# Eight-core decoder of two layers: stage ends with centred rows, residuals added by TensorE, and L0 and L1 ends in another order

## The chip, the cores and the metric

The kernel runs on all 8 cores of one Trainium2 chip, one launch, with no exchange between cores. The metric is the device time in microseconds (us) of the slowest core. Engines are named as in the profile: PE is TensorE (PEld its weight loads), DVE is VectorE, ACT is ScalarE, POOL is GpSimd, SP is SyncE, which issues the DMAs. "L174" is line 174 of the kernel before.

## The reference, cut to what matters

Six sublayers, each followed by a residual add and a layer norm without learned scale, on x of 4 x 256 x 512 in float32:

```python
x = layernorm(x + L0_attn(x))         # a0: causal self-attention, 32 heads of 16, one K/V head
x = layernorm(x + L0_xattn(x, ctx))   # x0: attention to 64 context rows, RMS-normed q and k
x = layernorm(x + L0_ffn(x))          # f0: base + top 2 of 8 experts of rank 16
x = layernorm(x + L1_attn(x))         # a1: causal self-attention, 32 heads of 128, 4 K/V heads
x = layernorm(x + L1_xattn(x, ctx))   # x1: attention to context and own rows
x = layernorm(x + L1_ffn(x))          # f1: base + experts over a learned threshold

def layernorm(x): m, v = mean(x), var(x); return (x - m) / sqrt(v + 1e-5)

def L0_ffn(x):                        # f0
    p = softmax(x @ W_gate.T); top_p, top_i = top_k(p, 2); route = one_hot(top_i) * top_p / sum(top_p)
    return x @ W_base.T + b_base + ((x @ A) * route) @ B

def L1_ffn(x):                        # f1
    adapted = softmax(x @ W_gate.T) - 0.125 * sigmoid(x @ W_thr + b_thr)
    w = adapted * (adapted >= 0); w = w / where(sum(w) == 0, 1, sum(w))
    return x @ W_base.T + b_base + 2 * ((x @ A) * w) @ B
```

## The kernel before

**Work and tiles.** Two cores share one of the 4 batches: both compute a0, x0, f0 and a1 for all its 256 rows (two tiles of 128 rows, `k.acc`), and each computes x1 and f1 for one tile (`k.own`). Products with weights are made in three float32r passes: `products` (L54) multiplies high by high, high by low and low by high parts. So each weight chunk (128 x 512) and each activation is split in two: ACT makes the high part by a copy (`split_high`, L160; `Norm.high`, L256), POOL the low part of weights by a subtraction (`split_low`, L174), DVE the low part of activations (`Norm.low`, L235).

**The weight stream.** `Stream` fetches batches of 4 chunks (1 MB) with SP into six raw buffers. Before SP fetches into a buffer again, it waits until the batch that lay there is wholly split (POOL's semaphore), so a late split on POOL delays the fetch six batches on: the split of x0_q1 gates that of x0_q2. The order of splits is written out by hand in each stage's ACT and POOL program.

**Stage ends.** The rows of a sublayer's output stand in PSUM (`YB`). `output` (one in each stage, L574 in a0, L1959 in x1) adds them on DVE to the rows in SBUF. `Norm.moments` (L220 bn_stats, L222 bn_aggr, L224 variance plus eps), `Norm.inverse_roots` on POOL (L242, power of -0.5) and `Norm.normalise` (L228, DVE) follow; then PE transposes the normalised rows (`Norm.transpose`, L249, four fp32 products of 128 columns), ACT and DVE split them, and the next stage's products begin. `boundary` runs this for two tiles one after the other.

**Mixtures (f0, f1).** `mixture` computes the expert head and gate (`head`, 144 columns), the base product in the bank `YB` (which starts with the bias as a product of one row with `bh`, `bl`), then the routing on DVE (`top_two` for f0, `over_threshold` for f1, a chain of small dependent operations), then raises the weighted expert outputs (`raise_weighted`, L1416: a transpose) and adds them with `up`. `spin` issues idle 512-column products that nobody reads.

**Steps.** x0 runs 8 groups of four heads; a1 and x1 run 16 steps of two heads, in which step p makes scores of p, queries of p + 2, `transpose` of the probabilities p - 1, `attend` (values) p - 2 and `project` p - 3. POOL multiplies the probabilities by the inverse sums (L1828 in x1) between its splits of the next weights; `ahead` says which. In x1 the split weights are x1_o (output weights, four chunks for two steps) and at the end f1_w (base weights of f1), whose splits all follow the last step. In x0 the first operations are context products (`context`, L797, 12 of them ahead of the first transposes), which need no rows of x.

Of the kernel before, what the change touches and what calls it, by code (L numbers as in the profile page):

```python
# [22 lines left out]
P = 128  # L23
# [16 lines left out]
Programs = namedtuple("Programs", "sync gpsimd scalar vector tensor output finish begun context_keys",  # L40
                      defaults=(None, None, None))

# [22 lines left out]
class Core:  # L65
    pass

# [134 lines left out]
class Norm:  # L202
# [3 lines left out]
    def __init__(self, ctx, k, tag, rows, tiles, banks):  # L206
        self.k, self.rows, self.tiles, self.banks = k, rows, tiles, banks
        self.rows_done = None
# [5 lines left out]
        self.m = semaphores(k, tag, "stats aggr var rstd normed tr hi lo")  # L214

    def moments(self, dve, t):
        nc, m = self.k.nc, self.m
        if self.rows_done is not None:
            dve.wait_ge(self.rows_done, t + 1)
        nc.vector.bn_stats(self.stats[:, t], self.rows[:, t]).then_inc(m.stats, 1)  # L220
# [3 lines left out]
        nc.vector.tensor_scalar(self.ve[:, t:t + 1], self.mv[:, t, 1:2], EPS, None, ALU.add).then_inc(m.var, 1)  # L224

    def normalise(self, dve, t):
        dve.wait_ge(self.m.rstd, t + 1)
        self.k.nc.vector.tensor_scalar(self.rows[:, t], self.rows[:, t], self.mv[:, t, 0:1], self.rs[:, t:t + 1],  # L228
                                       ALU.subtract, ALU.mult).then_inc(self.m.normed, 1)
# [8 lines left out]
    def inverse_roots(self, pool):  # L238
        k = self.k
        for t in range(self.tiles):  # L240
            pool.wait_ge(self.m.var, t + 1)
            k.nc.gpsimd.tensor_tensor(self.rs[:, t:t + 1], self.ve[:, t:t + 1], k.half[:], ALU.pow).then_inc(  # L242
                self.m.rstd, 1)
# [34 lines left out]
def boundary(dve, before, norm):  # L278

    before.output(dve, 0)  # L280
# [4 lines left out]
    before.output(dve, 1)  # L285
# [15 lines left out]
def l0_self_attention(own, k, a):  # L301
# [11 lines left out]
    def sb(name, shape, dt=F):  # L313
# [30 lines left out]
                   "max_done exp_done inv_done p_done t_ready out_act out_dve o_ready o_hi o_lo y_ready y_done bias_done")  # L344
# [169 lines left out]
    def vector(dve):  # L514
# [26 lines left out]
        for u in range(UB + 8):  # L541
# [18 lines left out]
            if u >= 8 and (u - 8) % UN in (1, UN - 1):  # L560
                c, qt = (u - 8) // UN, (u - 8) % UN // 4
                dve.wait_ge(m.o_hi, c * 2 + qt + 1)
# [7 lines left out]

    def output(dve, t):
        dve.wait_ge(m.bias_done, 1)
        dve.wait_ge(m.y_ready, t + 1)
        nc.vector.tensor_tensor(k.acc[:, t], YB[t][:], k.acc[:, t], ALU.add).then_inc(m.y_done, 1)  # L574
# [156 lines left out]
def l0_cross_attention(own, k, a, before, norm, context_tiles, small):  # L731
# [159 lines left out]
    def tensor(pe):  # L891
# [15 lines left out]
        for u in range(X0_GROUPS):  # L907
# [27 lines left out]
            if 0 < u < LAST - 1:  # L935
                for t in range(NT):
                    project(pe, u - 1, t)
# [1391 lines left out]
```

## Time and profile before

| what | value |
|---|---|
| median of 3 runs | 492.83 us |
| profiled execution | 493.09 us |
| its span on core 6, the slowest core | 491.1 us |
| PE / PEld busy | 466.6 us (95%) / 391.3 us (80%) |
| DVE / ACT / POOL busy | 259.4 us (53%) / 290.4 us (59%) / 312.9 us (64%) |
| HBM read | 66.34 MB, 136 GB/s over the span |

Busy shares are means over the whole span. PE sets the pace nearly everywhere, so what a stage end costs has to be read from the timeline at that end, not from the shares of the other engines. On core 6 the stages lie at: a0 to 70 us, x0 to 188, f0 to 204, a1 to 361, x1 to 474, f1 to 489.

### The profile page before, as it was taken

Reading aid. Unit: us, or ns where it says so; the run is one execution under the profiler, and the core shown is the slowest. Engines: PE = TensorE matmul, PEld = TensorE weight load, DVE = VectorE, ACT = ScalarE, POOL = GpSimd, SP = SyncE. Lnnn points to the kernel's source line nnn. Section 1 sums busy time; section 2 is a strip of 40 time slices with the busy share of each in tenths; the row PEclk is TensorE's granted clock in tenths of the full one; section 3 lists DMA queues with packets and bytes.
Section 4 is the critical chain, followed back from the end, with each engine's and each line's share of the span. In section 5 each row is a group of like instructions: output and inputs, shape, how many; then the busy total and the mean of one; then the engine's idle time right before and its main releaser. Section 6 shows DMA issues by size and latency. Waiting matters only on the chain.

```text
span 491.1 us, 8566 instructions; the slowest of 8 cores (486.9 to 491.1 us)
## 1 busy us (share of the span) xinstructions
PE 466.6 (95%) x3020; PEld 391.3 (80%) x3020; DVE 259.4 (53%) x601; ACT 290.4 (59%) x813; POOL 312.9 (64%) x276
## 2 busy tenths in 40 slices
PE   7999999899999999799999999999889999999984
PEld 5777556677777767589999989898668999999863
DVE  3798543565455486523564545444543455455534
ACT  4797524656655761424886767767713676766730
POOL 2499716665676855260998778787920396597750
PEclk9999999999999999989999999999999999999998
DMA  7987202995443444200096423334330276550000
GB/s 182 322 247 216 87 1 63 281 331 193 161 145 141 144 176 167 85 2 1 1 276 240 154 105 116 143 97 161 141 116 1 96 262 228 189 171 2 1 0 21
DMA packets 12249, 67.14 MB, mean 137 GB/s; under 512 B 2224, under 2 KB 2736, under 8 KB 4656
## 3 DMA queue, kind: packets, MB, share of 16 engines
q1 hardware_dynamic: 12208, 66.60, 40.7%
q8 instruction: 24, 0.39, 0.3%
q14 instruction: 17, 0.14, 0.1%
HBM read 66.34 MB, written 0.26 MB: 136 GB/s over the span
## 4 chain that ended last, share of the span: by engine, by line
PE 80%; DVE 5%; ACT 4%; issue 4%; DMA 3%; POOL 2%; SPq 0%; POOLq 0%; ACTq 0%
PE bank L54 50%; PE bank L1979 6%; PE bank L887 2%; PE bank L671 2%; PE bank L879 2%; PE bank L2001 2%; PE bank L654 2%; DMA w_raw<-in_a_wq 2%; DMA w_raw<-in_x_wq 1%; ACT w_high L160 1%; PE bank L920 1%; POOL w_low L174 1%; PE bank L1689 1%; ACT a_pb L494 1%; PE bank L268 1%
## 5 line engine op out<-in xcount | busy, mean ns | idle before, releaser
L174 POOL TENSOR_TENSOR w_low<-w_raw,w_high 128x512 fp32r<-128x512 f32 x158 | 203.3, 1309 | 53.9 <-ACT w_high L160 52.2
L160 ACT ACTIVATE w_high<-w_raw 128x512 fp32r<-128x512 f32 x152 | 86.8, 630 | 5.9 <-DMA w_raw<-in_x_wq 3.1
L54 PE MATMUL bank<-xT_high,w_high 128*128 128x256 f32 (+1 forms) x176 | 50.6, 287 | 2.6 <-DVE w_low L177 2.5
L54 PE MATMUL bank<-xT_high,w_low 128*128 128x256 f32 (+1 forms) x176 | 50.0, 284 | 0.0
L54 PE MATMUL bank<-xT_low,w_high 128*128 128x256 f32 (+1 forms) x176 | 49.9, 284 | 0.0
L1525 POOL TENSOR_TENSOR a_pb<-a_pb,a_rinv 128x512 f32<-128x512 f32 (+1 forms) x32 | 25.9, 831 | 33.1 <-DVE a_rinv L1639 33.1
L54 PEld LDWEIGHTS bank<-xT_high,w_high 128*128 128x128 f32 x176 | 33.1, 188 | 3.4 <-DVE w_low L177 2.7
L1576 ACT ACTIVATE a_pb<-bank,a_nmax 128x256 f32<-128x256 f32 x64 | 26.3, 416 | 13.5 <-DVE a_nmax L1631 12.3
L54 PEld LDWEIGHTS bank<-xT_low,w_high 128*128 128x128 f32 x176 | 33.1, 188 | 0.1
L54 PEld LDWEIGHTS bank<-xT_high,w_low 128*128 128x128 f32 x176 | 33.1, 188 | 0.0
L54 PE MATMUL bank<-w_high,a_oh 128*128 128x512 f32 x72 | 30.1, 417 | 2.6 <-DVE a_ol L1651 1.7
L1979 PE MATMUL bank<-x_xT,w_raw 128*128 128x128 f32 x256 | 31.0, 275 | 0.0
L406 POOL TENSOR_TENSOR a_pb<-a_pb,a_rinv 128x512 f32<-128x512 f32 x24 | 25.5, 1076 | 8.3 <-DVE a_rinv L555 8.3
L242 POOL TENSOR_TENSOR n_rs<-n_ve,minus_half 128x1 f32<-128x1 f32 x10 | 5.5, 552 | 39.0 <-DVE n_ve L224 39.0
L1979 PEld LDWEIGHTS bank<-x_xT,w_raw 128*128 128x128 f32 x256 | 30.3, 192 | 0.0
L54 PE MATMUL bank<-w_high,xT_high 128*128 128x512 f32 (+1 forms) x72 | 30.0, 417 | 0.0
L1828 POOL TENSOR_TENSOR x_pb<-x_pb,x_rinv 128x640 f32<-128x640 f32 x16 | 20.1, 1254 | 13.9 <-DVE x_rinv L1942 13.6
L494 ACT ACTIVATE a_pb<-bank,a_nmax 128x128 f32<-128x128 f32 (+1 forms) x64 | 26.6, 450 | 3.8 <-DVE a_nmax L511 3.6
L54 PE MATMUL bank<-w_high,a_ol 128*128 128x512 f32 x72 | 28.4, 395 | 0.0
L54 PE MATMUL bank<-w_low,a_oh 128*128 128x512 f32 x72 | 28.4, 395 | 0.0
L54 PE MATMUL bank<-w_high,xT_low 128*128 128x512 f32 (+1 forms) x72 | 28.4, 394 | 0.0
L54 PE MATMUL bank<-w_low,xT_high 128*128 128x512 f32 (+1 forms) x72 | 28.3, 393 | 0.0
(295 smaller groups left out, 1287.7 us busy)
## 6 DMA issues: line engine op xcount, KB each, us to landing
w_raw<-in_x_wq SPq DMA_DIRECT2D x16, 1024.0 KB, 6.0
w_raw<-in_x_wo SPq DMA_DIRECT2D x16, 1024.0 KB, 5.8
w_raw<-in_a_wo SPq DMA_DIRECT2D x9, 1024.0 KB, 6.6
w_raw<-in_a_wq SPq DMA_DIRECT2D x8, 1024.0 KB, 7.8
w_raw<-in_x_wk SPq DMA_DIRECT2D x3, 1024.0 KB, 17.8
w_raw<-in_x_wv SPq DMA_DIRECT2D x3, 1024.0 KB, 8.2
w_raw<-in_f_w SPq DMA_DIRECT2D x2, 1024.0 KB, 5.1
w_raw<-in_a_wk SPq DMA_DIRECT2D x1, 1024.0 KB, 5.3
```

The lines of the kernel that those rows point to most:

```text
L54: last = nc.tensor.matmul(out, lhsT, rhs, start=start and i == 0, stop=stop and i == len(passes) - 1, skip_group_check=cover)
L160: self.nc.scalar.activation(self.high[:, slot, c], raw, ACT.Copy).then_inc(self.m.high_act, 1)
L174: self.nc.gpsimd.tensor_tensor(self.low[:, slot, c], raw, f32(self.high[:, slot, c]), ALU.subtract).then_inc(self.m.low_pool, 1)
L406: nc.gpsimd.tensor_tensor(pv, pv, rinv[:, u % PBUF, 0:n].unsqueeze(2).to_broadcast([P, n, wd]), ALU.mult).then_inc(m.p_done, 1)
L494: last = nc.scalar.activation(pv[:, i], SB[u % 3][:, i * wd:(i + 1) * wd], ACT.Exp, bias=nmax[:, u % PBUF, i:i + 1], accum_out=rsum[:, u % ...
L654: last = nc.tensor.transpose(TB[u % 2][:, i * P:(i + 1) * P], pb[:, u % PBUF, i], k.ident[:])
L671: last = nc.tensor.matmul(OB[qt][strip * STRIP:(strip + 1) * STRIP, 0:P], vd[:, kt, odd], pt[:, u % 2, i * kts + kt], start=odd == 0 and k ...
L879: last = nc.tensor.matmul(SB[:, at:at + CTX], qT[:, h, t * P:(t + 1) * P], kT[:, u % QUARTER, u // QUARTER], start=True, stop=True)
L1525: last = nc.gpsimd.tensor_tensor(pv, pv, rinv[:, p % 2, :, q:q + 1].to_broadcast([P, 2, S - q * P]), ALU.mult)
L1576: last = nc.scalar.activation(pb[:, p % 2, j, q, q * P:], score(j, q), ACT.Exp, bias=nmax[:, p % 2, j, q:q + 1], accum_out=rsum[:, p % 2, ...
L1828: nc.gpsimd.tensor_tensor(pb[:, p % 2], pb[:, p % 2], rinv[:, p % 2].unsqueeze(2).to_broadcast([P, 2, KEYS]), ALU.mult).then_inc(m.p_done, 1)
L1979: last = nc.tensor.matmul(QB[p % 2][:, h * P:(h + 1) * P], weights[:, kt * HD:(kt + 1) * HD], xT[:, kt], start=kt == 0, stop=kt == KT - 1)
```

## The change

**Rows centred, the factor moved (n2 ahead of f0, n5 ahead of f1).** `normalise` only subtracts the mean there; the rows stay without the factor rs = 1/sqrt(var + eps). The layer norm after the mixture takes the common factor out again, with its eps scaled by var + eps (`floor`, `eps`). The gate's exponential takes rs as its scale and -peak * rs as its bias; the mixture's bias is multiplied by sd = 1/rs (`offsets` on ACT) and added to the rows by POOL (`shifted`), instead of two products of one row each. `over_threshold` works without the softmax's sum as a divisor: it is seven operations instead of nine.

**Residuals by PE.** Where `adds` is False (tile 0 ahead of f0, the tile ahead of f1 and the last one) the rows are added to `YB` by one fp32 product with the identity (`residual`), and moments and normalise read PSUM. Elsewhere DVE adds as before, now in `Norm.add`.

**Orders.** a0: the first add stands ahead of the wait for the last high part. x0: four context products stand ahead of a0's last projection, four behind the first transposes; on DVE moments and normalise of tile 0 come ahead of the key sums. f0: the base product of tile 0 is not halved, `raise_weighted(0)` stands ahead of `head(1)`, `up(0)` ahead of base 1; a1_q1 is no longer split by ACT in f0's program but in a1's, POOL splits a1_q0 behind the normalises. a1: `attend` 13 to 15 stand ahead of the projections, ACT leaves out or moves two splits near the end. x1: the f1_w splits are spread over the last four steps, the last two `attend` stand ahead of `project`. Two small splits (the bias's) are gone in f0 and f1.

```diff
+def residual(k, bank, rows):
+    k.nc.tensor.matmul(bank[:], k.ident[:], rows, start=False, stop=False)
...
 class Norm:
+    def source(self, t):
+        return self.rows[:, t] if self.adds[t] else self.sums.banks[t][:]
+    def add(self, dve, t):
+        if self.adds[t]:
+            dve.wait_ge(self.sums.ready, self.sums.counts[t])
+            self.k.nc.vector.tensor_tensor(self.rows[:, t], self.sums.banks[t][:], self.rows[:, t], ALU.add).then_inc(
+                self.m.added, 1)
...
+        eps = EPS
+        if self.floor is not None:
+            dve.wait_ge(self.floor.m.eps_done, t + 1)
+            eps = self.floor.eps[:, t:t + 1]
...
     def normalise(self, dve, t):
+        if self.centred:
+            nc.vector.tensor_scalar(self.rows[:, t], self.source(t), self.mv[:, t, 0:1], None, ALU.subtract).then_inc(
+                m.normed, 1)
+            self.variance(dve, t)
+            return
...
     # inverse_roots, POOL
+            if self.centred:
+                pool.wait_ge(m.rstd, t + 1)
+                k.nc.gpsimd.tensor_tensor(self.sd[:, own], self.ve[:, own], self.rs[:, own], ALU.mult).then_inc(
+                    m.sd_done, 1)
...
     # a0, DVE
+                if u == UB + 7:
+                    dve.wait_ge(m.bias_done, 1)
+                    norm.add(dve, 0)
                 dve.wait_ge(m.o_hi, c * 2 + qt + 1)
...
     # x0, PE
+        context(pe, 1, [0])
         before.finish(pe)
-        context(pe, 1, range(KT - 1))
+        context(pe, 1, [1])
         norm.transpose(pe, 0)
+        context(pe, 1, [2])
         w.wait(pe, "x0_q0")
...
+        residual(k, YB[0], k.acc[:, 0])
         for t in range(NT):
             project(pe, LAST - 1, t)
...
     # x0, DVE
+        norm.moments(dve, 0)
         nc.vector.tensor_scalar(wqk[:], k.norms[:, 0:1], k.norms[:, 1:2], HD ** -0.5, ALU.mult,
                                 ALU.mult).then_inc(m.w_done, 1)
-        before.output(dve, 0)
-        norm.moments(dve, 0)
+        norm.normalise(dve, 0)
+        norm.add(dve, 1)
+        norm.moments(dve, 1)
         dve.wait_ge(m.k_sq, 1)
...
     # mixture, POOL
+        for t in range(tiles):
+            pool.wait_ge(m.offset_done, t + 1)
+            pool.wait_ge(norm.m.tr, t + 1)
+            nc.gpsimd.tensor_tensor(rows[:, t], rows[:, t], offset[:, t], ALU.add).then_inc(m.shifted, 1)
         for name in beside[:1]:
-            pool.wait_ge(norm.m.normed, tiles)
             w.split_low(pool, name, 3)
-        for name in beside[1:2]:
-            pool.wait_ge(m.hw_done, tiles)
-            w.split_low(pool, name, 1)
...
     # mixture, ACT
     def exponentials(act, t):
+        act.wait_ge(norm.m.rstd, t + 1)
         act.wait_ge(m.nmax_done, t + 1)
+        nc.scalar.activation(e[:, t], logits(t), ACT.Exp, bias=nmax[:, t:t + 1],
+                             scale=norm.rs[:, t:t + 1]).then_inc(m.exp_done, 1)
...
+        nc.scalar.activation(offset[:, t], bias[:], ACT.Copy, scale=norm.sd[:, t:t + 1]).then_inc(m.offset_done, 1)
...
     # mixture, PE
+        pe.wait_ge(small.made, 2)
+        spin(k, spare, 4 if thresholded else 1)
         norm.transpose(pe, 0)
-        spin(k, spare, 3 if thresholded else 2)
+        spin(k, spare, 3)
         head(0).then_inc(m.head_ready, 1)
...
-        base(0, range(half))
+        base(0, range(KT))
         if tiles > 1:
+            half = KT // 2
+            raise_weighted(0)
             head(1).then_inc(m.head_ready, 1)
+            up(0)
             base(1, range(half))
-            up(0)
+            raise_weighted(1)
             base(1, range(half, KT))
-            raise_weighted(1)
             up(1)
         else:
-            spin(k, spare, 2)
             raise_weighted(0)
+            pe.wait_ge(m.shifted, 1)
+            residual(k, YB[0], rows[:, 0])
             up(0)
...
     # a1, ACT
+        norm.high(act, 0)
+        w.split_high(act, "a1_q1", 3)
+        norm.high(act, 1)
...
     # a1, PE
         transpose(STEPS - 1)
+        project(STEPS - 3, 0)
         attend(STEPS - 2)
-        spin(k, QB, 3)
-        for p in range(STEPS - 3, STEPS - 1):
-            project(p, 0)
+        project(STEPS - 3, 1)
         attend(STEPS - 1)
+        project(STEPS - 2, 0)
         project(STEPS - 1, 0)
-        for p in range(STEPS - 3, STEPS):
+        for p in range(STEPS - 2, STEPS):
             project(p, 1)
...
     # x1
+    SPREAD = STEPS - KT
+    final = [(f"x1_o{j}", i) for j in range(NH // QUAD) for i in range(QUAD)] + [("f1_w", i) for i in range(KT)]
     def ahead(p):
-        return (f"x1_o{p // 2}", p % 2 * 2 + 1) if p < STEPS else ("f1_w", KT - 1)
+        return final[2 * p + 1 + max(0, p - SPREAD + 1)]
...
+            if p == STEPS:
+                residual(k, YB, k.own[:, 0])
             if 1 <= p < STEPS + 1:
                 transpose(p - 1)
-            if p == STEPS + 1:
+            if STEPS <= p < STEPS + 2:
                 attend(p - 2)
...
+                n1 = Norm(ctx, k, "n1", k.acc, NT, k.ps[5:7], (True, True))
+                n2 = Norm(ctx, k, "n2", k.acc, NT, k.ps[5:7], (False, True), centred=True)
+                n3 = Norm(ctx, k, "n3", k.acc, NT, (k.ps[5], k.ps[1]), (True, True), floor=n2)
+            n4 = Norm(ctx, k, "n4", k.acc, NT, k.ps[1:3], (True, True))
+        n5 = Norm(ctx, k, "n5", k.own, 1, k.ps[3:4], (False,), centred=True)
+        n6 = Norm(ctx, k, "n6", k.own, 1, [], (False,), floor=n5)
```

## Rows read from the trace of the kernel before

**Rows 1.** Table of cores: span and granted clock of TensorE, as a share.

```profile
core 6: 491.1 us, clock 0.993
```

**Rows 2.** Chain that ended last, 62 to 104 us: start, duration, what.

```profile
76.04 4.98 POOL w_low L174 x4
81.04 7.31 DMA w_raw<-in_x_wq
```

**Rows 3.** Timeline, end of a0: start us, duration us, engine, line, [idle before <- releaser].

```profile
70.64 2.79 PE L797 MATMUL bank<-w_raw,ctx_raw 128*64 128x512 f32 x12
...
72.14 0.55 DVE L228 TENSOR_SCALAR acc<-acc,n_mv,n_rs 128x512 f32<-128x512 f32 x1
...
75.30 0.54 DVE L228 TENSOR_SCALAR acc<-acc,n_mv,n_rs 128x512 f32<-128x512 f32 x1
...
95.58 1.07 PE L920 MATMUL bank<-first,x_q 128*128 128x128 f32 x8 [1.76 <-DVE x_ul L978]
```

**Rows 4.** Timeline, x0's end, f0 and the start of a1.

```profile
182.17 0.50 PE L54 MATMUL bank<-x_uh,x_pth 128*128 128x512 f32 x1 [0.80 <-DVE x_ptl L982]
...
190.56 0.66 PE L249 MATMUL bank<-first,acc 128*128 128x128 f32 x4 [0.83 <-DVE acc L228]
...
202.75 0.50 PE L54 MATMUL bank<-f_uh,f_hth 128*128 128x512 f32 x1 [0.69 <-DVE f_htl L1315]
...
203.03 2.54 POOL L174 TENSOR_TENSOR w_low<-w_raw,w_high 128x512 fp32r<-128x512 f32 x2 [7.40 <-ACT w_high L160]
...
205.53 0.55 POOL L242 TENSOR_TENSOR n_rs<-n_ve,minus_half 128x1 f32<-128x1 f32 x1
...
206.72 0.66 PE L249 MATMUL bank<-first,acc 128*128 128x128 f32 x4 [1.61 <-DVE acc L228]
```

**Rows 5.** Busy time by stretch, core 6 first, then core 1 (columns below).

```profile
208.00:212.00 4.00, 3.79 (x13) 3.05 (x13) 1.48 (x4) 0.07 (x1) 2.87 (x3) 0.58 0.02 6
...
204.00:208.00 4.00, 2.04 (x11) 1.16 (x10) 2.21 (x6) 2.83 (x6) 1.78 (x3) 1.00 0.00 0
208.00:212.00 4.00, 4.00 (x20) 3.17 (x21) 1.93 (x4) 1.17 (x2) 3.17 (x4) 1.00 0.02 6
```

The columns of Rows 5: stretch in us, its length, busy us (x instructions) of PE, PEld, DVE, ACT and POOL, granted clock as a share of full speed, DMA share, GB/s.

**Rows 6.** Timeline, end of a1 and start of x1.

```profile
350.62 0.63 PE L1689 MATMUL bank<-first,a_pb 128*128 128x128 f32 x4 [0.97 <-DVE a_ptl L1646]
...
356.21 0.39 PE L54 MATMUL bank<-a_pth,a_vh 128*128 128x512 f32 x1
...
359.08 0.47 PE L54 MATMUL bank<-w_high,a_oh 128*128 128x512 f32 x1 [1.68 <-DVE a_ol L1651]
...
365.19 0.60 PE L249 MATMUL bank<-first,acc 128*128 128x128 f32 x4
```

**Rows 7.** Timeline, last steps of x1.

```profile
461.29 1.25 POOL L1828 TENSOR_TENSOR x_pb<-x_pb,x_rinv 128x640 f32<-128x640 f32 x1 [0.44 <-DVE x_rinv L1942]
...
465.18 1.25 POOL L1828 TENSOR_TENSOR x_pb<-x_pb,x_rinv 128x640 f32<-128x640 f32 x1
...
468.70 0.59 ACT L1886 ACTIVATE x_pth<-bank 128x512 fp32r<-128x512 f32 x1
...
470.51 0.39 PE L54 MATMUL bank<-x_pth,x_vh 128*128 128x256 f32 x1 [0.61 <-DVE x_pth L1949]
```

**Rows 8.** Timeline, f1 and the store.

```profile
474.56 0.69 DVE L1959 TENSOR_TENSOR own<-bank,own 128x512 f32<-128x512 f32 x1 [1.89 <-PE bank L54]
...
476.24 0.15 DVE L224 TENSOR_SCALAR n_ve<-n_mv 128x1 f32<-128x1 f32 x1
...
477.05 0.55 DVE L228 TENSOR_SCALAR own<-own,n_mv,n_rs 128x512 f32<-128x512 f32 x1 [0.66 <-POOL n_rs L242]
...
483.69 0.27 PE L1416 MATMUL bank<-first,f_hw 128*128 128x128 f32 x1
...
484.65 0.50 PE L54 MATMUL bank<-f_uh,f_hth 128*128 128x512 f32 x1 [0.69 <-DVE f_htl L1315]
...
488.71 0.35 SPq L2189 DMA_DIRECT2D out<-own  x1
```

## Prediction before the run

> **What bounds the kernel now.** I read the page first: PE is busy for 95% of the span, so a gain can only come from places where PE stands still or is slow. The table of cores comes next: core 6 is the slowest at 491.1 us [rows 1]. The profiled execution took 493.09 us, so 2.0 us lie outside the span; the median of the runs shown is 492.83. All sums below are made against 493.09 on core 6. The chain of work that ended last shows where PE is not the last to arrive, and that is at the four stage ends which the diff touches; I then read the timeline of each end. The stages are a0, x0, f0 (layer 0) and a1, x1, f1 (layer 1).
>
> End 1 (a0 to x0): the chain leaves PE, goes through POOL's splitting of batch x0_q1 to 81.02, then through a fetch of 7.31 us which waits for it [rows 2], and comes back to PE only at 95.58, after PE has idled 1.76 us [rows 3]. End 2 (x0, f0, a1): PE waits 1.61 us for the first normalise, whose root on POOL began at 205.53, behind two weight splits (2.54 us) [rows 4]; after that wait core 6 runs four microseconds at a granted clock of 0.58, core 1 the same stretch at 1.00 [rows 5]. End 3 (a1 to x1): PE waits until 350.62 and again 1.68 us until 359.08 [rows 6]. End 4 (x1, f1): four splits of f1's weights stand on ACT ahead of the last probabilities (468.70) [rows 7]; then a serial tail of some 14 us follows [rows 8].
>
> **End 1, price about -0.1 us.** Four of the 12 context products (0.93 us of 2.79) go ahead of the last projection, into a PE gap, and four behind the transposes; the first add moves ahead of a DVE wait. PE thus reaches its first transposes about 1.3 us earlier (two times 0.93, less some 0.45 of waiting for the normalise) [rows 3]. But the chain does not run there. POOL may begin x0_q1 only after both normalises, and the second is not earlier: DVE now does, after the first normalise (ending at 72.0: the row's 72.14 and 0.55, less the add of 0.69 that moves ahead [rows 3]), an add with its moments (1.68, as 474.56 to 476.24 [rows 8]), the variance (0.2), the key sums (0.69 as any DVE operation over 512 columns and 0.2 for a small one; they used to lie in a pause) and the low part (0.7): 75.4 for the second normalise, where the row has 75.30 [rows 3]. So POOL starts at 75.97 for 76.04, the fetch keeps its 7.31 us, and PE resumes at 95.5 as before. The 1.3 us become idle time: PE's wait grows from 1.76 to about 3.2 us. If the fetch did not bind, the end would give -1.3; bounds -1.3 and +0.3 (POOL late by one small DVE operation).
>
> **The clock behind that wait, price +1.2 us.** On core 6 the clock fell behind the wait of 1.61 us that ends at 206.72 [rows 4]; core 1, where PE was busy for 2.04 of 4 us there, kept it. Four microseconds at 0.58 instead of 1.00 lose 1.7 us [rows 5]; 0.58 means the lower of the two levels, 1.2 and 2.4 GHz, for most of that stretch. The new wait in x0 is longer and has no spinning in it, and PE sets the pace from 95.5 on. Bounds 0 (core 1) and 1.7 (core 6); I take 1.2, as the longer wait is nearer to core 6's and part of the slow stretch can pass while PE still waits. The Trainium skill (TensorE: Matmul & The Clock Gate, HAM oscillation) says that an array which waits between bursts goes back to half clock and begins the next burst cold; that speaks against moving PE's work ahead of a wait that stays. By the rule the whole 1.7 would be paid (486.1 in all), by core 1's row nothing (484.4); the trace agrees with the rule on core 6 only.
>
> **End 2, price -4.7 us.** The add of tile 0 goes to PE as one fp32 product of 512 columns; the nearest row is four fp32 transposes of 128 columns, 0.66, and PE idles 0.80 us at that place for DVE [rows 4], which hides it. Moments and the centred normalise read PSUM directly (0.69, the price of the DVE add that reads PSUM) and no longer wait for the root: variance and root took 476.24 to 477.05, 0.81 [rows 8]. So the transposes come at 189.2 for 190.56: add -0.73 (0.69 and a hand-over), root -0.81, PSUM instead of SBUF +0.14 (0.69 for 0.55). Adding durations from there, the base products run 192.8 to 195.6 (twelve at 0.233, the pace of the context products [rows 3]), then the raise of tile 0, head 1, up 0 to 197.7, half of base 1, a wait of 0.6 for DVE's second top-two, raise 1, the rest, and up 1 ends at 202.0, where the row has 202.75 plus 0.80 [rows 4]: -1.5. Hidden on the way: ACT's two bias products (0.6 to 0.7, as its 512-column copy [rows 7]) between its high parts, POOL's two row additions (1.27 each) which end at 195.0 and 198.1, needed at 196.95 and 201.25; if they came last, each would cost up to its 1.27. DVE is free at 200.65 and adds tile 0 then, two microseconds sooner; POOL has only a1_v's two splits (to 200.7) before the root, a1_q0 having moved behind the normalises. So the root starts at 202.5 for 205.53 and the transposes at 203.7 for 206.72: -3.0. PE's wait there shrinks to 0.35 us, so the clock should hold: -1.7. What is queued behind: POOL splits a1_q0 from 206.9, two chunks (2.5 us) ready for a query at 211; ACT splits a1_q1 (2.2 us) between the high parts, while PE is in the eight products. Bounds -2.0 (DVE's second tile late by one top-two, no clock gain) and -5.5.
>
> **End 3, price -2.2 us.** attend(13) goes ahead of project(12), attend(14) and (15) ahead of the projections; ACT drops two splits (1.14) ahead of pth(14). Transposes of step 15 are then bound by POOL's probabilities alone: 350.3 for 350.62 [rows 6]. Adding durations (a projection of one step and tile is six products, 1.40; from the start of an attend to the first product that uses it, 2.87 as 356.21 to 359.08): attend 14 starts at 352.3 behind one projection, attend 15 at 355.2 for 356.21, project(15,0) at 358.1 for 359.08 and ends at 359.5. Only two projections (2.8) follow, not three, and 3.1 from the add to the transposes, as in [rows 8] (474.56 to the normalise's end at 477.6), lets these start at 363.0 for 365.19. x1_v's splits move behind, POOL ends them at 360.0, needed at 363.4; without that cover up to 2 us. Bounds -1.0 and -3.0.
>
> **End 4, price -1.7 us.** The four f1 splits are spread over the last four steps, one more each on ACT (0.55) and POOL (1.27, half of the 2.54 in [rows 4]). ACT's stall ahead of 468.70 (1.1 us) goes. But POOL then has three splits and one product, 5.0 us, in steps of 3.89 (461.29 to 465.18 [rows 7]): its last product starts near 467.1 for 465.18, and what waits behind it is the transposes of step 15, 468.4 for 466.7 (465.18 and 1.25, and a hand-over). PE then has attend 14 and project 13 to do, and attend 15 starts at 471.4 for 470.51: +0.8, bounds 0 and +2.4 (two steps of 1.2). From there the tail loses the add (0.73) and the root wait (0.81), less 0.14: transposes -1.4; the threshold chain loses two links but gains one ahead of the exponential (-0.1); base ends before it, and with the two spins gone the raise comes 1.8 earlier than 483.69. The residual product (0.66) fits the 0.96 between raise and up. The last add (0.73) goes, the last normalise reads PSUM (+0.14): -2.5 in all. Hidden: POOL's row addition (1.27), done 3 us before it is used.
>
> **Sum.** -0.1 -4.7 -2.2 -1.7 = -8.7: 484.4. With +1.2 for the clock: 485.6; against the median (0.26 below the profiled time) 485.3.
>
> **Rivals.**
> - The clock holds in x0: 484.4. For it: core 1; against: the wait is nearly twice the present one.
> - POOL becomes the bound of x1's last steps, +2.4 or more, and its delay runs on into the projections: 487 to 488.5. For it: 5.0 us of work against 3.88; against: 0.4 to 3 us of slack in the steps ahead.
> - The fetch does not bind: end 1 gives its -1.3, no longer wait and no fall: 483.1. Against it: the 7.31 us in the chain.
> - Slower: the clock falls in x0 at 95.5 and stays low. At 1.7 us for every 4 us, the gain of 8.7 is eaten after some 21 us at the low level, and beyond it the kernel is slower, 493 or more. Against it: core 6 was back after 4 us.
> - The change does not take the root off the path, since the exponential needs it as a scale. It is ready 2 us before the head in f1; should that cover go, end 4 loses 0.8, and the time is 486.4. I count it with the forecast.
>
> **How the numbers follow.** Forecast 0.45, clock holds 0.25, POOL bound 0.15, fetch free 0.12, slower 0.03. About 2% (9.9 us, so below 483.0) can be told from no change. Faster takes half of the free fetch, a fifth of the held clock and the far edge of the forecast: 0.17. Slower 0.03, within 2% 0.80. The range runs from the free fetch with the far gains of ends 2 and 3 (483.1 less twice 0.8: 481.5) to the POOL case with end 1's far bound (488.5 and 0.3: 488.8).
>
> **What would show it.** PE resumes at 95 to 96 in x0 although its transposes are 1.3 us earlier; a granted clock below 1.00 there, and 1.00 at end 2; a1's first value products some 3 us nearer to x0's end; transposes of x1 2.2 us nearer to a1's step 15; POOL's last probability product about 1.9 us later against the step, and under 12 us from the last x1 product to the store. It would be wrong if the fetch started early, if PE waited in f0 for POOL's additions, or if the last x1 steps stretched by more than 2 us.

## The result and the profile after

The changed kernel takes 487.96 us (median of 4 runs, 487.12 to 488.37), 0.9889 of the kernel before, with a 95% interval of 0.987 to 0.9909: about 5.5 us less. The forecast was 485.3, that is 7.5 less, with a range of 481.5 to 488.8; "within 2%" had the chance 0.80, and that is what came; the time lies 2.7 us above the forecast, inside the range. The profiled execution took 488.24 us. The table of cores of the changed kernel, which answers to [rows 1]:

```profile
core 1: 486.5 us, clock 0.990
core 2: 480.5 us, clock 0.996
...
core 6: 482.5 us, clock 0.996
```

The slowest core is another one now, and the cores lie 6.0 us apart. So the sum has to be followed along one core. The following stretches are worked out from starts in the timeline (the end of a0 is the start of its last projection): the last projection of a0, and the first transposes of x0, f0, a1, x1 and f1 (for f0 means: the first transposes ahead of f0, and so on).

| stretch, us | before, core 6 | after, core 1 | difference | forecast |
|---|---|---|---|---|
| to the end of a0 | 69.77 | 71.78 | +2.01 | 0 |
| end of a0 to f0 | 120.79 | 118.15 | -2.64 | -0.26 |
| f0 to a1 | 16.16 | 17.73 | +1.57 | -1.64 |
| a1 to x1 | 158.47 | 154.42 | -4.05 | -3.9 |
| x1 to f1 | 112.46 | 111.50 | -0.96 | -0.6 |
| f1 to the end | 13.49 | 12.88 | -0.61 | -1.1 |
| span | 491.14 | 486.46 | -4.68 | -7.5 |

The forecast column cuts the four prices at the same places: end 2's -4.7 is -1.36 ahead of f0, -1.64 in f0 and -1.7 for the clock in a1; end 4's -1.7 is -0.6 and -1.1.

**End 1.** The chain that ended last, on core 1, at the place of [rows 2] (start, duration, what), and the timeline of PE there, which answers to the last line of [rows 3]:

```profile
77.36 5.02 POOL w_low L180 x4
82.39 6.66 DMA w_raw<-in_x_wq
```

```profile
73.75 0.66 PE L290 MATMUL bank<-first,acc 128*128 128x128 f32 x4
...
96.28 1.06 PE L961 MATMUL bank<-first,x_q 128*128 128x128 f32 x8 [1.93 <-DVE x_ul L1020]
```

The chain is the one forecast: split on POOL, fetch, PE's wait, which is longer (1.93 us; before 1.48 on this core, 1.76 on core 6). But it binds on cores 1, 3, 5 and 7 only. On the other four PE waits 0.69 us for ACT, and their stretch from a0's end to f0 is 116.9 us. What separates them is the length of the fetch, which all issue 10.6 us after a0's end: 6.29 to 7.35 us on the four, 4.66 to 5.21 on the others (in the kernel before: 6.80 to 7.31 on cores 1, 2, 4 and 6, 4.92 to 5.17 on the others).

**End 2.** The timeline of f0 on core 1: routing of tile 0 (193 to 196) and tile 1 (199 to 202) on DVE, POOL's work beside it, and PE.

```profile
193.94 0.95 DVE L1383 TENSOR_TENSOR f_diff<-f_e 128x64 f32<-128x64 f32 x1 [0.56 <-ACT f_e L1326]
194.93 0.23 DVE L1385 TENSOR_TENSOR f_more<-f_diff,f_floor 128x64 f32<-128x64 f32 x1
...
199.01 0.23 DVE L1383 TENSOR_TENSOR f_diff<-f_e 128x64 f32<-128x64 f32 x1 [0.48 <-ACT f_e L1326]
199.27 1.20 DVE L1385 TENSOR_TENSOR f_more<-f_diff,f_floor 128x64 f32<-128x64 f32 x1
200.50 0.22 DVE L1387 TENSOR_REDUCE f_over<-f_more 128x8 f32<-128x64 f32 x1
200.75 0.88 DVE L1389 SCALAR_TENSOR_TENSOR f_rank<-f_over,f_e 128x8 f32<-128x8 f32 x1
...
193.52 1.29 POOL L1319 TENSOR_TENSOR acc<-acc,f_offset 128x512 f32<-128x512 f32 x1
...
199.03 2.58 POOL L180 TENSOR_TENSOR w_low<-w_raw,w_high 128x512 fp32r<-128x512 f32 x2
...
202.46 0.33 PE L1466 MATMUL bank<-first,f_hw 128*128 128x128 f32 x1 [2.28 <-DVE f_hw L1418]
...
207.66 0.60 PE L290 MATMUL bank<-first,acc 128*128 128x128 f32 x4
```

One and the same operation takes 0.23 us in one tile and 0.95 or 1.20 in the other. The long ones lie beside a POOL instruction, and they end where it ends: 193.94 and 0.95 is 194.89, POOL's addition (193.52 and 1.29) ends at 194.81; 199.27 and 1.20 is 200.47, POOL's first split of two ends at about 200.32; 200.75 and 0.88 is 201.63, the second ends at 201.61. The operation with one input (f_over) keeps its 0.22 us beside POOL. So tile 1's weighted experts come 1.7 us late, and PE waits 2.28 us where the forecast had 0.6. The stretches that follow, core 1 first, then core 3 (columns as in [rows 5]):

```profile
200.00:204.00 4.00, 1.72 (x8) 1.32 (x8) 3.10 (x8) 1.17 (x3) 1.60 (x2) 0.99 0.30 70
204.00:208.00 4.00, 4.00 (x14) 3.12 (x14) 3.10 (x8) 1.18 (x3) 0.55 (x1) 0.59 0.47 197
...
204.00:208.00 4.00, 3.71 (x18) 2.55 (x16) 3.13 (x7) 1.88 (x5) 0.55 (x1) 1.00 0.54 225
```

The clock falls behind this wait on six of eight cores; cores 3 and 7 keep it. f0 to a1 takes 17.7 us on the six, 16.62 on the two. The fall of [rows 5] at 208 to 212 is gone, as forecast; in its place stands one at 204 to 208 on core 1.

**End 3 and end 4.** The timeline on core 1, answering to [rows 6] (first four lines), [rows 7] (next four) and [rows 8]:

```profile
349.25 0.66 PE L1736 MATMUL bank<-first,a_pb 128*128 128x128 f32 x4 [0.66 <-POOL a_pb L1572]
...
354.24 0.47 PE L55 MATMUL bank<-a_pth,a_vh 128*128 128x512 f32 x1 [0.30 <-DVE a_ol L1702]
...
357.21 0.47 PE L55 MATMUL bank<-w_high,a_oh 128*128 128x512 f32 x1 [0.31 <-DVE a_ol L1702]
...
362.08 0.66 PE L290 MATMUL bank<-first,acc 128*128 128x128 f32 x4
...
459.81 3.79 POOL L180 TENSOR_TENSOR w_low<-w_raw,w_high 128x512 fp32r<-128x512 f32 x3
463.54 1.27 POOL L1880 TENSOR_TENSOR x_pb<-x_pb,x_rinv 128x640 f32<-128x640 f32 x1
...
464.86 0.88 PE L2048 MATMUL bank<-first,x_pb 128*128 128x128 f32 x6 [0.69 <-POOL x_pb L1880]
...
467.92 0.28 PE L55 MATMUL bank<-x_pth,x_vh 128*128 128x256 f32 x1
...
471.83 0.70 DVE L241 BATCH_NORM_STATS2 n_stats<-bank 128x6 f32<-128x512 f32 x1 [1.84 <-PE bank L55]
...
472.78 0.75 DVE L260 TENSOR_SCALAR own<-bank,n_mv 128x512 f32<-128x512 f32 x1
...
473.58 0.66 PE L290 MATMUL bank<-first,own 128*128 128x128 f32 x4 [0.86 <-DVE own L260]
...
483.17 0.81 DVE L265 TENSOR_SCALAR own<-bank,n_mv,n_rs 128x512 f32<-128x512 f32 x1 [0.66 <-POOL n_rs L280]
...
484.01 0.35 SPq L2238 DMA_DIRECT2D out<-own  x1
```

In a1 the waits of 0.97 and 1.68 us became 0.66, 0.30 and 0.31. In x1 the last steps are bound by POOL: three splits and one product, 5.0 us, and PE waits for the product. The normalise that reads PSUM takes 0.75 (centred) and 0.81 (with the factor), where the row of before has 0.55 in SBUF.

### The profile page after: what moved, and what is told of

Its sections match the earlier page's. It is cut to its first block, busy times and chain, and to the rows that moved or that the text cites. A ratio compares the mean times of both kernels' runs of the same rounds, so it can differ in the third digit from the quotient of the medians.

```text
span 486.5 us, 8592 instructions; the slowest of 8 cores (480.5 to 486.5 us)
## 1 busy us (share of the span) xinstructions
PE 467.3 (96%) x3014; PEld 390.5 (80%) x3014; DVE 260.4 (54%) x601; ACT 291.9 (60%) x817; POOL 314.6 (65%) x280
## 4 chain that ended last, share of the span: by engine, by line
PE 77%; POOL 7%; DVE 6%; ACT 4%; DMA 3%; issue 3%; SPq 0%; POOLq 0%; ACTq 0%; DVEq 0%
PE bank L55 46%; PE bank L2026 5%; POOL w_low L180 4%; PE bank L926 3%; PE bank L710 2%; PE bank L918 2%; PE bank L693 2%; DMA w_raw<-in_a_wq 2%; PE bank L2048 2%; DMA w_raw<-in_x_wq 1%; PE bank L961 1%; PE bank L1736 1%; POOL x_pb L1880 1%; ACT a_pb L535 1%; PE bank L1725 1%
## 5 line engine op out<-in xcount | busy, mean ns | idle before, releaser
L1103 DVE TENSOR_REDUCE x_qv<-x_q 128x4 f32<-128x512 f32 x16 | 10.7, 666 | 33.4 <-ACT x_q L998 33.4
```

Source lines behind the costliest of these rows:

```text
L1103: nc.vector.tensor_reduce(qv[:, t * PER:(t + 1) * PER], grouped(q2[:, t]), AX.X, ALU.add).then_inc(m.q_sum, 1)
```

## The experiments

The stretches below are worked out as in the table. Each kernel is the changed one with one edit, unless said otherwise. In experiments 1 to 8 each was run once, so what is read is the stretch on all eight cores, not the time of the run.

**1. POOL's splits away from tile 1's routing.**

```diff
-        w.split_low(pool, "a1_v", 1)     # x0's end
+        w.split_low(pool, "a1_v", 2)
...
             nc.gpsimd.tensor_tensor(rows[:, t], rows[:, t], offset[:, t], ALU.add).then_inc(m.shifted, 1)
+            if t == 0:
+                for name in beside[:1]:
+                    pool.wait_ge(m.hw_done, 1)
+                    w.split_low(pool, name, 3)
```

> The changed kernel, with POOL's two splits of a1_v (chunks 2 and 3, beside tile 1's routing at 199.03 to 201.61) taken out of the way: chunk 2 at the end of x0, chunk 3 right behind tile 0's routing. Nothing else is moved. My theory (a DVE operation that reads two operands from SBUF is held until POOL's running instruction ends): the comparison of tile 1's routing goes back from 1.20 us to 0.23 and the ranking from 0.88 to 0.17, PE's wait of 2.28 us shrinks to about 0.5, the clock holds, and the stretch from f0's first transposes to a1's, 17.7 us on most cores, becomes 14.7. Rival (tile 1's routing is late because of its exponential and the new order of raise, head and up): those operations keep their lengths and the stretch stays at 17.7.

Timeline of DVE in this kernel, core 0, tile 1:

```profile
200.83 0.22 DVE L1385 TENSOR_TENSOR f_diff<-f_e 128x64 f32<-128x64 f32 x1 [0.48 <-ACT f_e L1328]
201.09 0.22 DVE L1387 TENSOR_TENSOR f_more<-f_diff,f_floor 128x64 f32<-128x64 f32 x1
201.35 0.22 DVE L1389 TENSOR_REDUCE f_over<-f_more 128x8 f32<-128x64 f32 x1
201.60 0.17 DVE L1391 SCALAR_TENSOR_TENSOR f_rank<-f_over,f_e 128x8 f32<-128x8 f32 x1
```

PE's wait is 0.60 us (core 0), the clock holds, and f0 to a1 takes 14.93 to 14.96 us on all eight cores, 1.7 less than on the cores that had kept the clock and 2.8 less than on the others. The comparison and the ranking of tile 1 take 0.22 or 0.23 and 0.17 us on all eight. Tile 0's comparison, still beside POOL's addition, keeps its 0.95. The rival falls.

**2. The wait filled.**

```diff
             base(1, range(half))
+            spin(k, spare, 9)
             raise_weighted(1)
```

> The changed kernel, with nine idle products of 512 columns (2.1 us) in PE's wait of 2.28 us ahead of tile 1's raise. If the low granted clock at 200 to 208 comes from this wait, it holds at 1.00 there and the stretch from f0's first transposes to a1's becomes 16.6 us on every core, as it was on the two cores that kept the clock, for 17.7. If the clock has nothing to do with it: 17.7 stays, or 17.8 from the last idle product.

f0 to a1 is 16.65 to 16.67 us on all eight cores, and the granted clock is 1.00 on all of them in each four microseconds from 196 to 208. So of the 2.8 us, 1.07 are the clock behind the wait (cores 3 and 7 of the changed kernel, which kept it, took 16.62 too) and 1.7 the wait itself. That the filling is what held the clock is less sure: with the same wait unfilled, the clock fell on 6 cores of 8 in the first profile, but on 4, 3, 1, 1, 3 and 1 in those of experiments 4 to 8 and 10, 19 of 56 in all.

**3. POOL's splits in pieces, at the same place.**

```diff
+                for j in range(4):
+                    q = slice(j * P, (j + 1) * P)
+                    last = nc.gpsimd.tensor_tensor(w.low[:, slot, c, q], raw[:, q], f32(w.high[:, slot, c, q]),
+                                                   ALU.subtract)
+                last.then_inc(w.m.low_pool, 1)
```

> The changed kernel, with each of the two POOL splits of a1_v in f0 cut into four instructions of 128 columns, at the same place. If DVE's operation is held until the end of the POOL instruction that runs, and no longer, the comparison falls from 1.20 us to 0.6 at most and the ranking from 0.88 to 0.55 at most, and the stretch from f0's first transposes to a1's falls by 0.8 to 1.3 us. If DVE is held or slowed for all the time that POOL works, both stay near 1.2 and 0.9, or grow with POOL's overhead for eight instructions.

Timelines of POOL and DVE, core 0:

```profile
200.76 3.46 POOL L1327 TENSOR_TENSOR w_low<-w_raw,w_high 128x128 fp32r<-128x128 f32 x8
...
201.00 0.37 DVE L1394 TENSOR_TENSOR f_more<-f_diff,f_floor 128x64 f32<-128x64 f32 x1
...
201.65 0.17 DVE L1398 SCALAR_TENSOR_TENSOR f_rank<-f_over,f_e 128x8 f32<-128x8 f32 x1
```

POOL works all through the routing, and even longer (3.46 us for 2.58), yet the comparison takes 0.37 and the ranking 0.17. f0 to a1 is 15.07 to 15.10 us on five cores; on cores 1, 6 and 7, where the ranking met a piece, it took 0.49 and the stretch is 15.40. That is more gain than expected, because on five cores the ranking fell between two pieces and the clock held on all eight. DVE is held for the rest of one POOL instruction, not slowed for the time that POOL works. The Trainium skill says the same (SBUF — State Buffer, Who interferes with whom): DVE and GpSimd share a pair of SBUF ports, which is an exclusive lock, an operation of DVE with two SBUF inputs contends for it with one of GpSimd that reads SBUF, and the order of issue decides who blocks. The runs here agree with that: 0.95, 1.20 and 0.88 us beside POOL, 0.22, 0.22 and 0.17 without.

**4. The split that gates x0's fetch, brought forward.**

```diff
+            if u == UB + 3:                       # a0, ACT
+                w.split_high(act, "x0_q1", 3)
...
             if u in beside:                       # a0, POOL
                 w.split_low(pool, *beside[u])
+        w.split_low(pool, "x0_q1", 3)
```

> The changed kernel, with the splits of x0_q1 brought forward into a0's end: ACT's high parts into its pause of 5.2 us, POOL's low parts into its pause of 7.4 us, so that the fetch of x0_q2 can start some 10 us sooner. My theory (on the cores where PE waits 1.6 to 2.6 us at 94 to 97, the chain from POOL's split through the fetch of x0_q2 sets the end): PE's wait there falls to 0.7 on all cores, and the stretch from the end of a0 to f0's first transposes is 116.9 us on all eight, where four of them had 117.8 to 120.4. Rival (the rate of the DMA engines sets it, whenever the fetch starts): those cores keep their wait and 118.

Timelines of POOL, of SP's queue and of PE, core 5:

```profile
65.77 5.01 POOL L180 TENSOR_TENSOR w_low<-w_raw,w_high 128x512 fp32r<-128x512 f32 x4 [1.18 <-ACT w_high L166]
...
70.80 0.33 SPq L143 DMA_DIRECT2D w_raw<-in_x_wq  x1
...
94.51 1.09 PE L964 MATMUL bank<-first,x_q 128*128 128x128 f32 x8 [0.69 <-ACT x_q L996]
```

The fetch is issued at 70.80; in the changed kernel it is issued at 82.39 on core 1, whose a0 ended 0.5 us later. The stretch from a0's end to f0 is 116.91 to 116.94 us on all eight cores, though the fetches are as long as before (4.68 to 7.44 us). So the rival falls as it was put: with an early start none of them binds. With the late start both count, as the lengths under End 1 show.

**5. x1's last steps: POOL's part of the spread undone.**

```diff
-            w.split_low(pool, *final[2 * p + max(0, p - SPREAD)])
+            w.split_low(pool, *final[2 * p])
...
-            w.split_low(pool, *ahead(p))
+            w.split_low(pool, *final[2 * p + 1])
...
+        w.split_low(pool, "f1_w", KT - 1)
```

> The changed kernel, with POOL's four low parts of f1_w behind the last step of x1 again (two splits and one product a step), while ACT's high parts stay spread. My theory (POOL with three splits and a product, 5.0 us, in steps of 3.9 makes the last probabilities late, by 1.4 us, and PE waits 0.67 us for them): the last product on POOL comes 1.4 us sooner against the first transposes of x1, attend 15 0.5 us sooner, and the stretch from x1's first transposes to f1's is 111.0 us for 111.5. Rival (PE's own work sets those steps): 111.5 stays; or the late low parts of f1_w hold up f1's base products, and the tail of 12.88 grows.

x1 to f1 takes 110.58 to 110.62 us, 0.9 less, more than the 0.5 expected; the tail stays at 12.8 to 13.1. POOL's last product comes 1.07 us sooner and attend 15 0.9 (104.94 us after x1's first transposes on core 1, 105.84 in the changed kernel, 105.35 in the one before). So spreading the splits costs 0.9 us on POOL; what is left of the new order gains 0.4, but how much of that is ACT's spread was not tried alone.

**6. a1's end: PE's order as before.**

```diff
-            if p == STEPS - 1:
-                attend(p - 2)
             if p >= 3:
...
-            if 2 <= p < STEPS - 1:
+            if p >= 2:
                 attend(p - 2)
...
         transpose(STEPS - 1)
-        project(STEPS - 3, 0)
         attend(STEPS - 2)
-        project(STEPS - 3, 1)
+        spin(k, QB, 3)
+        for p in range(STEPS - 3, STEPS - 1):
+            project(p, 0)
         attend(STEPS - 1)
-        project(STEPS - 2, 0)
         project(STEPS - 1, 0)
-        for p in range(STEPS - 2, STEPS):
+        for p in range(STEPS - 3, STEPS):
             project(p, 1)
```

> The changed kernel, with PE's order at the end of a1 as before (attends behind projections, three idle products); ACT keeps its two splits fewer. The stretch from a1's first transposes to x1's was 157.07 and became 154.45 us. My theory (PE's order gives nearly all of it, ACT's splits only what lies ahead of the last transposes): it goes back to 156.5 to 157.1. Rival (the splits that ACT drops carry it): at most 155.3.

The stretch is 155.72 to 155.90 us, between the two. PE's order gives 1.3 of a1's 2.6 us. Of the other 1.3, 0.9 lie ahead of it: transposes of step 15 come 142.5 us after a1's first ones in the kernel before (core 1), 141.6 here and in the changed kernel. 0.5 of these were there by step 12, in equal parts: a step takes 8.51 us before, 8.47 after (experiment 9). The last 0.4 lie between these transposes and those of x1, which come 14.6 us later in the kernel before, 14.2 here and 12.85 in the changed kernel; 0.3 of it is a gap ahead of the projections of step 14 (core 1, 352.52 to 353.05 us, where two products are else 0.23 apart) that is gone here. Whether ACT's fewer splits closed it was not tried alone.

**7. The last two residuals on DVE.**

```diff
-        n5 = Norm(ctx, k, "n5", k.own, 1, k.ps[3:4], (False,), centred=True)
-        n6 = Norm(ctx, k, "n6", k.own, 1, [], (False,), floor=n5)
+        n5 = Norm(ctx, k, "n5", k.own, 1, k.ps[3:4], (True,), centred=True)
+        n6 = Norm(ctx, k, "n6", k.own, 1, [], (True,), floor=n5)
```

The two products with the identity are left out with it.

> The changed kernel, with the last two residuals (ahead of f1 and ahead of the store) added by DVE in SBUF again, and no product with the identity for them. My terms: each add costs 0.73 us on the path, and the normalise gains 0.07 to 0.26 as it reads SBUF: x1's stretch 111.5 becomes 112.0 to 112.2, the tail 12.88 becomes 13.3 to 13.5. Rival (the fp32 product with the identity takes as long on PE as the add on DVE): both stay within 0.1.

x1 to f1 takes 111.92 to 111.96 us (+0.45), the tail 13.34 to 13.37 (+0.5). By the working the add costs 0.73; its removal brings 0.45, since the normalise then reads PSUM: 0.75 us for 0.49 and 0.81 for 0.55.

**8. The rows ahead of f1 normalised in full.** (The first line stands in `moments`, the second in `normalise`.)

```diff
-        if not self.centred:
+        if not self.centred or self.tiles == 1:
             self.variance(dve, t)
...
-        if self.centred:
+        if self.centred and self.tiles > 1:
             nc.vector.tensor_scalar(self.rows[:, t], self.source(t), self.mv[:, t, 0:1], None, ALU.subtract).then_inc(
```

> The changed kernel, with the rows ahead of f1 normalised in full again (the transposes wait for the root on POOL) and a factor of 1 in the exponential, the bias and eps; the number of operations stays. My term: variance, root and hand-overs come back on the path, 0.8 us, so that x1's stretch of 111.5 becomes 112.3, and the tail from f1's transposes stays at 12.9. Rival (the root is on the path anyway, since the exponential needs it): no more than 0.2 in all, by a shorter tail.

x1 to f1 takes 112.39 to 112.44 us (+0.93). So the root was worth 0.9 on the path, and the exponential does not wait for it, as the tail did not get shorter on the cores that kept their clock. PE then waits 1.81 us ahead of the transposes, and on cores 2, 3 and 4 the tail became 15.8 us, on core 1 14.2, with a granted clock of 0.50 at 476 to 480 on core 3; on the other four it stayed at 12.9 to 13.0, with the clock at 1.00 at 476 to 480.

**9. The kernel before, profiled again.**

> The kernel before, profiled once more. In the first profile of it a step of a1 took 8.52 us where every profile of the changed kernel has 8.48, which is 0.5 us of a1's 2.6 us that no edit explains. If that belongs to the kernel, the stretch from a1's first transposes to x1's is 157.1 us again on the cores whose clock holds; if it belonged to that execution, 156.6 or less. And if the spread of a0's end over the cores, 67.9 to 69.8 us then and 67.1 to 72.6 in the changed kernel, is the change's doing, it is narrow again; if not, up to 72 here too.

a1 to x1 is 157.03 to 157.13 us again on the seven cores whose clock held (158.56 on the other), so the half microsecond belongs to the kernel. Products of 512 columns follow one another at 0.233 us in a1 before and 0.2295 after (means over some 170 spacings; in x0 and x1 0.231 in both kernels). Why they are faster in a1 was not tried and stays open. a0 ended at 68.4 to 72.5 us on the cores here, so its spread is not the change's doing.

**10. The changed kernel again, beside the three mended orders (experiments 1, 4 and 5 together).**

> The changed kernel itself, once more, beside the next run on the same chip. Both theories: about 488 us, 0.989 of the kernel before.

> The changed kernel with three orders mended: POOL's a1_v splits away from tile 1's routing in f0, the low parts of f1_w behind x1's last step on POOL, and x0_q1 split in a0's pauses. If the three stretches add up as they stood alone: 116.9 us from the end of a0 to f0's first transposes on every core (1.2 to 3.4 less on the cores where the fetch decided), 14.95 from f0's transposes to a1's (1.7 to 2.8 less), 110.6 for x1 (0.9 less); together about 5 us on the slowest core, so 483 us and 0.978 of the kernel before. If one mended order takes the cover from another, or the slowest core's start in a0 sets the time: a ratio above 0.983.

The changed kernel takes 488.81 us, 0.9883 of before (0.9865 to 0.99); the mended one 483.1 us, 0.9761 (0.9738 to 0.9785). Its stretches are 116.9, 14.95 and 110.6 us on all eight cores, as each stood alone. The cores now differ only by where a0 ends (67.9 to 73.2 us). This version beats both: its times are 481.69 to 484.83 us, and the fastest of the changed kernel is 487.98.

## Why the prediction was right and wrong, step by step

- **The sign and the order of size were right; the gain was forecast 2 us too large** (7.5 for 5.5), and that is made of misses of both signs. On the cores of the table, a0 and f0 missed by +2.0 and +3.2 us, the stretch ahead of f0 by -2.4, the rest by less than 0.6 each. That the sum came so near is in part luck.
- **End 1, -0.1: mis-sized.** From a0's end to x0's transposes took 1.97 us for 3.59, so 1.6 were gained where 1.3 were forecast. "POOL starts at 75.97 for 76.04" failed: POOL started 5.58 us after the last projection of a0, before 6.24 (76.01), so the chain through the fetch moved forward too, by 0.66. The second normalise came 0.6 earlier, not 0.1 later: the first one started 1.38 us after the last projection, before 2.37, so moving the add and one small operation out of its way saved 1.0, not 0.7, and the operations between the two overlap (from the end of the first to the start of the second 3.0 us; the working's terms add up to 3.5 and end at 75.47, not 75.4). And before, POOL started behind the root of the keys (75.03 and 1.02), 0.2 after the second normalise; the working left that out. The fetch did not keep its 7.31 us either: 6.66 on core 1. So PE's wait, forecast at 3.2, was 1.57 to 2.61 on the bound cores. On core 1, bound before and after, the stretch to f0 fell by 2.3 us (118.15 for 120.48), on the free ones by 2.8. That the fetch binds was right for four cores of eight before and after; I had read one core, the one with the longest fetch, and taken its chain for all. Experiment 4 shows that the late start is what lets it bind.
- **The clock behind x0's wait, +1.2: failed on the core that sets the time.** Core 1 waited 1.93 us at 96.28 and kept its clock. The mechanism exists on core 7, which waited longer and fell (PE's wait on core 7; then the stretch on core 1 and on core 7, columns as in [rows 5]):

```profile
94.42 1.06 PE L961 MATMUL bank<-first,x_q 128*128 128x128 f32 x8 [2.61 <-DVE x_ul L1020]
...
96.00:100.00 4.00, 3.72 (x21) 3.22 (x22) 2.05 (x5) 2.21 (x5) 2.92 (x4) 1.00 1.03 291
...
96.00:100.00 4.00, 4.00 (x15) 3.20 (x14) 0.25 (x1) 1.35 (x4) 3.89 (x4) 0.62 0.93 311
```

  Core 7's stretch from x0's to f0's transposes was 118.39 us, against 115.79 to 116.36 on the other bound cores; 1.5 us of that is the clock, the rest the longer wait. So the price, 1.2 with the bounds 0 and 1.7, was of the right size where the clock fell, and nothing elsewhere. In the second profile of the changed kernel three of the four bound cores fell, behind waits of 2.02, 2.31 and 2.90 us. What the forecast took from the Trainium skill (TensorE: Matmul & The Clock Gate, HAM oscillation), that an array which waits between bursts begins the next one cold, came true behind some of these waits and not behind others: 2.02 us fell, 2.10 on core 5 did not.
- **End 2, -4.7: the step that failed.** Ahead of f0 the forecast of -1.36 is near the mark, as the free cores show: -2.8 for both ends, of which 1.6 lie in end 1 and 1.2 here. In f0 the step "a wait of 0.6 for DVE's second top-two" failed: 2.28 us, since POOL's two splits of a1_v held DVE's operations. The forecast named these splits and their end (200.7), but counted only POOL's time, not what they do to DVE; the row was there before the change, too (core 6): the first comparison took 0.52 us, to the end of POOL's splits, the second 0.23:

```profile
193.11 2.52 POOL L174 TENSOR_TENSOR w_low<-w_raw,w_high 128x512 fp32r<-128x512 f32 x2 [0.96 <-DVE acc L228]
...
195.19 0.52 DVE L1325 TENSOR_TENSOR f_diff<-f_e 128x64 f32<-128x64 f32 x1
...
197.61 0.23 DVE L1325 TENSOR_TENSOR f_diff<-f_e 128x64 f32<-128x64 f32 x1 [0.33 <-ACT f_e L1284]
```

  Experiments 1 to 3 show it: 1.7 us for the wait, 1.07 for the clock behind it where it fell. With the splits moved, f0 to a1 took 14.95 where the forecast had 14.5. The residual by PE and the centred rows ahead of f0 were not tried alone. The clock in a1 came back as forecast, with 1.4 us for 1.7 (158.47 on core 6, 157.08 on core 1 before; no fall there after).
- **End 3, -2.2: right in size, its parts not.** Measured -2.6 against cores whose clock held. (The working's own terms, 359.5 and 3.1, add up to 362.6, not 363.0, which is -2.6.) PE's order gave 1.3, not the 1.9 that the working leaves for it (-2.2 less the 0.3 for step 15). Of the rest, step 15's transposes came 0.9 earlier, not 0.3, and 0.5 of that is steps that became shorter all through a1, which the forecast did not have; what ACT's splits gave was not measured alone.
- **End 4, -1.7: sum right within 0.2, by misses that cancel.** x1's steps: +0.8 forecast, and +0.5 measured at attend 15 (105.84 us after x1's transposes on core 1, 105.35 on core 1 of before). POOL as the bound of the last steps, with its last product 1.9 us later, was right in kind: 1.4 later. The tail to f1's transposes gained 1.47 for 1.4. What was mis-sized is the last part, -1.1 forecast and -0.6 measured. Of the 0.5, the last normalise, which reads PSUM with mean and factor in 0.81 us, not 0.69, is 0.12; the raise came 0.3 nearer to the transposes, not 0.4; raise to up took 1.03 for 0.96, and the last variance 0.21 for 0.15; and the working's own terms (a raise 1.8 earlier, -0.73 and +0.14) add up to -2.4, not -2.5.
- **a0 was taken as unchanged.** It ended 2.0 us later on the core that sets the time. This is the spread between cores, which the kernel before has too (experiment 9), but the slowest core of eight carries the worst of it, and a forecast for one core cannot hold it. On core 1 it comes from the start of a0: PE waits 2.48 us for the split of the first query weights, and the clock falls behind that wait (on core 0 the wait is 0.97, the clock stays at 1.00, and a0 ends 3.2 us earlier):

```profile
12.09 0.39 PE L55 MATMUL bank<-xT_high,w_high 128*128 128x256 f32 x1 [2.48 <-DVE w_low L183]
...
12.00:16.00 4.00, 3.91 (x21) 3.91 (x21) 2.53 (x6) 2.52 (x6) 1.03 (x3) 0.59 1.05 387
```

- **The rivals.** "The clock holds" is what happened in x0 on core 1. "POOL becomes the bound of x1's last steps" happened at 0.5 to 0.9 us instead of 2.4. "The fetch does not bind" held on four cores. The slower case did not come near: on core 7 the clock was back at 1.00 within six microseconds.

## What to carry to other kernels

Before an engine that pauses is given work, look at what it shares with the engine that is on the path: two POOL subtractions of 1.3 us each in SBUF, put beside a chain of small DVE operations of which some have two SBUF inputs, cost 1.7 us and on some cores a clock fall, and moving them to pauses of the chain gave it back. Where a fetch binds, an earlier start of PE's work pays in full only if the split that gates this fetch moves too; follow the fetch back to the split that frees its buffer, and look for a pause to split in. Read a stage end on all cores, since a chain can bind on half of them, and read the clock on all cores of more than one profile before it is priced.

## What the runs showed of the hardware

- A DVE operation with two SBUF inputs beside a POOL operation on SBUF ends when POOL's instruction ends: 0.22 us became 0.95 to 1.20, and four shorter POOL instructions in place of one brought 1.20 back to 0.37.
- The granted clock falls behind some waits and not behind others of the same length: behind 2.28 us in f0 on 19 of 56 cores in seven profiles (1.1 us lost), behind 1.8 us ahead of f1 in experiment 8 on four of eight (up to 2.9 us lost), and on none of eight in the one profile where the wait in f0 was filled with idle products.
- One and the same fetch of 1 MB took 4.66 to 5.21 us on four cores and 6.29 to 7.35 on the other four, in one execution.
- Products of 512 columns follow each other 1.5% faster in a1 after the change (0.2295 us for 0.233) at the same granted clock of 1.00. The cause is open.
